# Roots of the variances on ScalarE, scatters of an image in one sequence, and changes at the stages' borders

### What does this kernel compute?

```python
def conv_block(x):
    out = conv1x1(x, w_pre, b_pre)                    # 128 -> 256 channels
    out = dpool(out, sigma)                           # log of a 5x5 Gaussian mean of exp(out), per channel
    out = displace(out, offsets)                      # bilinear shift, per channel
    att = sigmoid(batchnorm(conv1x1(x, w_att, b_att), g_att, be_att))
    out = x + conv1x1(out * att, w_post, b_post)      # 256 -> 128 channels
    return relu(batchnorm(out, g_bn, be_bn))

def attn(n):                                          # n: 16 x 1024 x 128
    return softmax(n @ n.T / sqrt(128)) @ n

def ffn(n):                                           # 16384 tokens
    top_p, top_idx = top_k(softmax(n @ Wr + br), 2)
    weights = top_p / top_p.sum(-1)
    xn = (n - mean(n)) * rsqrt(var(n) + 1e-5)
    h = gelu(einsum(xn * ln_g + ln_b, W1) + b1)       # per expert, 128 -> 512, exact gelu
    y = einsum(h, W2) + b2
    return sum(weights[k] * y[top_idx[k]] for k in range(2))

x = conv_block(x)
t = tokens(x)
t = t + attn(layernorm(t))
t = t + ffn(layernorm(t))
return images(t)
```

### Which lines change?

The reciprocal roots of the two layer norms' variances are made on ScalarE (exponential of minus half the logarithm) instead of with a power on GpSimd; one of them, of the last image, stays on GpSimd. The 16 scatters of an image stand in one sequence. The first quarter of the first group's rows is loaded ahead of the weights, the weights are split first, and the exponentials of sigma come behind the first copy. On VectorE the low half of the second exponential block comes ahead of the next image's statistics. The first experts' block is turned and its weights are taken ahead of the last two context blocks. The second table is made in parts behind the steps 17 to 26 of the experts. One block of experts, 135 instead of 136, is run.

```diff
@@ -49,7 +49,7 @@
 REGION = IMAGES * TOKENS + TOK
 ALL_FULL = IMAGES * TOP * TOKENS // TOK
-FFN_BLOCKS = ALL_FULL + EXPERTS
+FFN_BLOCKS = ALL_FULL + EXPERTS - 1
 EARLY_FULL = EARLY * TOP * TOKENS // TOK
 EARLY_SURE = EARLY_FULL - EXPERTS
@@ -69,7 +69,7 @@
 def blocks_for(n):
 
-    return (max(n + 1, EARLY) * TOP * TOKENS) // TOK + EXPERTS
+    return (max(n + 1, EARLY) * TOP * TOKENS) // TOK + EXPERTS - 1
@@ -551,6 +552,8 @@
         SCATTERS = 16 * TOP * BLOCKS
         TABLE_STEP = IMAGES - 2
+        TABLE_PARTS = (17, 18, 20, 22, 24, 26)
+        assert TABLE_PARTS[0] >= 2 * TURN and TABLE_PARTS[5] < EARLY_SURE - 4
         assert TABLE_STEP >= EARLY + 2
         assert merge_block(MERGED - 1) + SP_AHEAD < FFN_BLOCKS
@@ -613,10 +616,16 @@
                              d["x"][k0:k1].rearrange("b c n -> c b n")).then_inc(done, 16)
 
+            def load_first_rows(y0, y1, done):
+                part = x_sb[:, 0:PER * TOKENS].rearrange("p (b n) -> p b n", n=TOKENS)
+                sp.dma_start(part[:, :, y0 * SIDE:y1 * SIDE],
+                             d["x"][0:PER].rearrange("b c n -> c b n")[:, :, y0 * SIDE:y1 * SIDE]).then_inc(done, 16)
+
+            load_first_rows(0, 8, x_loaded[0])
             sp.dma_start(w_att[:, :], d["w_att"]).then_inc(wts_loaded, 16)
             sp.dma_start(w_pre[:, :], d["w_pre"]).then_inc(wts_loaded, 16)
             sp.dma_start(sigma[:, :], d["sigma"]).then_inc(wts_loaded, 16)
-            load_x(0, 0, PER, x_loaded[0])
+            load_first_rows(8, SIDE, x_reloaded[0])
             sp.dma_start(b_pre[:, :], d["b_pre"]).then_inc(rows_loaded, 16)
             sp.dma_start(off_y[:, :], d["off_y"]).then_inc(rows_loaded, 16)
@@ -718,7 +727,7 @@
             def results_stored(blocks):
                 for r in range(RING):
-                    sp.wait_ge(y_stored[r], 16 * SUB * blocks // RING)
+                    sp.wait_ge(y_stored[r], 16 * SUB * len(range(r, blocks, RING)))
 
             sp.wait_ge(relu_done, IMAGES)
@@ -854,15 +863,9 @@
                     settle(nc.gpsimd)
                     if not spread:
-                        scatter(range(0, 3))
-                if runs(b + 1):
-                    pool.wait_ge(ln1_var_ready, b + 2)
-                    at_least(pool, normed, b + 1)
-                    nc.gpsimd.tensor_tensor(ln1_rstd, ln1_var, half_pow[:, 0:BLOCKS], ALU.pow).then_inc(ln1_pow, 1)
-                if runs(b - 3) and not spread:
-                    scatter(range(3, BLOCKS))
+                        scatter(range(BLOCKS))
                 for j in range(BLOCKS):
-                    if j == 5 and runs(b - 1):
+                    if j == 5 and b == IMAGES:
                         pool.wait_ge(ln2_var_ready, b)
                         nc.gpsimd.tensor_tensor(ln2_roots.rearrange("p a t -> p (a t)"),
@@ -890,15 +893,15 @@
             nc.scalar.preload_act_table_set("natural_log_exp_and_others")
 
-            act.wait_ge(norm_exp, 1)
-            nc.scalar.activation(tmp_row[:, :], sigma[:, :], ACT.Exp).then_inc(norm_exp, 1)
-            nc.scalar.activation(norm[:, :], sigma[:, :], ACT.Exp, scale=4.0).then_inc(norm_exp, 1)
-
-
-
             act.wait_ge(dist_made, 1)
+            act.wait_ge(wts_loaded, 16 * N_WTS)
             for w, parts in ((w_att, w_att_parts), (w_pre, w_pre_parts)):
                 nc.scalar.copy(parts[:, 0, :], w[:, :]).then_inc(w_high, 1)
+
+            def norm_exps():
+                act.wait_ge(norm_exp, 1)
+                nc.scalar.activation(tmp_row[:, :], sigma[:, :], ACT.Exp).then_inc(norm_exp, 1)
+                nc.scalar.activation(norm[:, :], sigma[:, :], ACT.Exp, scale=4.0).then_inc(norm_exp, 1)
 
             def copy_gate(g, t, s):
@@ -912,10 +915,15 @@
                 if isinstance(t, int) and t == 0:
                     act.wait_ge(x_loaded[g], 16)
+                elif g == 0 and not isinstance(t, int):
+                    act.wait_ge(x_reloaded[0], 16)
+                if isinstance(t, int) and t == 0:
                     if g == LATE:
                         act.wait_ge(x_low, LATE * GROUP_TILES)
                 at_least(act, pre_done, g * GROUP_TILES + t - 1)
                 nc.scalar.copy(by_row(parts_of(g)[:, s, 0]), x_rows_of(g, t)).then_inc(x_gathered, 1)
+                if g == 0 and isinstance(t, int) and t == 0:
+                    norm_exps()
                 g, t = behind(g, t, 1)
                 if g >= 0:
@@ -1006,6 +1014,12 @@
                 if isinstance(b, int) and b == -1:
                     relu(0)
+
+                def roots(dst, var, logged, done):
+                    nc.scalar.activation(dst, var, ACT.Ln).then_inc(roots_logged, 1)
+                    act.wait_ge(roots_logged, logged)
+                    nc.scalar.activation(dst, dst, ACT.Exp, scale=-0.5).then_inc(done, 1)
+
                 for j in range(BLOCKS):
                     if runs(b):
@@ -1019,6 +1033,15 @@
                             act.wait_ge(z_turned, 2 * (b - 2) + k + 1)
                             copy(zn_cols[:, k * BANK:(k + 1) * BANK], tp[k], zn_copied)
+                    if j == 2 and runs(h):
+                        act.wait_ge(ln1_var_ready, h + 1)
+                        at_least(act, normed, h)
+                        roots(ln1_rstd, ln1_var, h + 1 + max(h - 2, 0), ln1_pow)
+                    if j == 5 and runs(q) and q < IMAGES - 1:
+                        act.wait_ge(ln2_var_ready, b)
+                        at_least(act, zn_ready, q)
+                        roots(ln2_roots.rearrange("p a t -> p (a t)"), ln2_vars.rearrange("p a t -> p (a t)"),
+                              min(h + 1, IMAGES) + q + 1, ln2_pow)
                     if j == 4 and runs(h):
                         act.wait_ge(normed, h + 1)
@@ -1042,9 +1065,8 @@
 
             def gelus(i, r, runs):
-                if isinstance(i, int) and i == 0:
-                    act.wait_ge(ctx_step, IMAGES * BLOCKS)
-                    nc.scalar.preload_act_table(ACT.Gelu)
+                if i == 0:
+                    act.wait_ge(ctx_step, IMAGES * BLOCKS - 2)
                 q, s, slot = i - 1, (r - 1) % 2, (r - 1) % RING
                 if runs(q):
@@ -1060,6 +1082,9 @@
                         nc.scalar.copy(in_parts[:, r % 2, 0, :], ps[:, 0, (r % 2) * TOK:(r % 2 + 1) * TOK]
                                        ).then_inc(in_high, 1)
+                if i == 0:
+                    act.wait_ge(ctx_step, IMAGES * BLOCKS)
+                    nc.scalar.preload_act_table(ACT.Gelu)
                 merge(i)
@@ -1130,6 +1155,10 @@
 
             dve.wait_ge(wts_loaded, 16 * N_WTS)
+            for k, (w, parts) in enumerate(((w_att, w_att_parts), (w_pre, w_pre_parts))):
+                dve.wait_ge(w_high, k + 1)
+                nc.vector.tensor_tensor(parts[:, 1, :], w[:, :], parts[:, 0, :], ALU.subtract).then_inc(w_split, 1)
+
             link(nc.vector.tensor_tensor(tmp_row[:, :], sigma[:, :], sigma[:, :], ALU.mult))
             link(nc.vector.tensor_scalar(tmp_row[:, :], tmp_row[:, :], EPS, -2.0, ALU.add, ALU.mult))
@@ -1142,10 +1171,6 @@
 
 
-
-            for k, (w, parts) in enumerate(((w_att, w_att_parts), (w_pre, w_pre_parts))):
-                dve.wait_ge(w_high, k + 1)
-                nc.vector.tensor_tensor(parts[:, 1, :], w[:, :], parts[:, 0, :], ALU.subtract).then_inc(w_split, 1)
 
             link(nc.vector.reciprocal(norm[:, :], tmp_row[:, :]))
@@ -1482,16 +1507,18 @@
                     link = linker(dve, choose, (b - 2) * CHOOSE)
                 for j in range(BLOCKS):
+                    if j == 0 and b == IMAGES:
+                        experts(0, 0, lambda q: q >= 0)
                     if j == 0 and runs(b - 2):
                         tail_rows()
                     if j == 7 and runs(b):
                         exps_low(j)
                     if j == 1 and runs(q):
                         add_context()
+                    if j == 1 and runs(b):
+                        exps_low(j)
                     if j == 1 and runs(h):
                         head_norm()
-                    if j == 1 and runs(b):
-                        exps_low(j)
                     if j == 2 and isinstance(b, int) and PEAKS_FROM <= b < PEAKS_FROM + EXPERTS:
                         find_peak(b - PEAKS_FROM)
@@ -1527,9 +1554,8 @@
                     if isinstance(b, int) and b == TABLE_STEP:
                         early_table(j)
-                    woven(b, j, experts)
-                    if isinstance(b, int) and b == IMAGES + 2:
-                        late_table(j)
+                    if j > 0 or b != IMAGES:
+                        woven(b, j, experts)
@@ -1588,7 +1614,7 @@
                                                         ALU.logical_shift_right))
                     link(nc.vector.tensor_copy(seg_ends, seg_ends_i))
-                if j == 1:
+                if j == TABLE_PARTS[1]:
                     nc.vector.tensor_copy(scan(0, 0, EXPERTS), seg_ends[:, 0:EXPERTS])
```

(40 more changed lines are left out.)

### What does the profiler show before the change?

How to read it: one execution, slowest core, us unless ns; L and a number is a source line. 1 busy time by engine, 2 the same in 40 slices (tenths; PEclk the granted TensorE clock), 3 DMA queues, 4 the chain that set the end, 5 groups by cost and what they waited for, 6 DMA issues and landing times.

```text
span 1469.9 us, 35847 instructions
## 1 busy us (share of the span) xinstructions
PE 1362.4 (93%) x11401; PEld 1193.1 (81%) x11401; DVE 1005.3 (68%) x3325; ACT 975.1 (66%) x1823; POOL 953.6 (65%) x889
## 2 busy tenths in 40 slices
PE   6998999998896999999998998888989999999995
PEld 5887999997563777777777876687889999999995
DVE  6886777776575578888888588765444566665663
ACT  4556888885574666666665466565556788877775
POOL 4777888885342126777777377677776656565664
PEclk9998999999897999999999899999999999999998
DMA  7640000002762002112111011122232455544433
GB/s 285 233 185 11 0 0 0 0 0 92 295 200 75 1 2 90 42 45 94 57 39 45 22 37 37 56 84 85 87 117 88 140 189 178 176 124 163 126 116 107
DMA packets 76563, 136.82 MB, mean 93 GB/s; under 512 B 13780, under 2 KB 54236, under 8 KB 76160
## 3 DMA queue, kind: packets, MB, share of 16 engines
q1 hardware_dynamic: 56784, 91.94, 18.9%
q0 software_dynamic: 16896, 34.64, 6.9%
q10 hardware_dynamic: 2736, 8.39, 1.5%
HBM read 72.91 MB, written 63.05 MB: 92 GB/s over the span
## 4 chain that ended last, share of the span: by engine, by line
PE 71%; DVE 13%; issue 5%; ACT 4%; POOL 4%; DMA 2%; DVEq 0%; ACTq 0%; POOLq 0%; SPq 0%
PE ps L1984 14%; PE ps L1966 11%; PE ps L1737 8%; PE ps L1844 8%; PE ps L1822 7%; PE ps L1746 4%; PE ps L1794 4%; PE ps L1753 4%; PE ps L1716 3%; PE ps L1724 2%; DVE maps L1337 2%; PE ps L1786 2%; PE ps L1975 2%; PE ps L1808 2%; PE ps L1885 1%
## 5 line engine op out<-in xcount | busy, mean ns | idle before, releaser
L881 POOL DMA_INDIRECT expert_out<-maps x272 | 282.8, 1040 | 160.0 <-DVE maps L1658 94.9
L1055 ACT ACTIVATE maps<-ps,maps 128x256 f32<-128x256 f32 x544 | 280.3, 571 | 120.2 <-PE ps L1966 119.1
L847 POOL DMA_INDIRECT routed<-maps x256 | 265.1, 1035 | 135.9 <-issue 75.5
L1984 PE MATMUL ps<-x_sb,maps 128*128 x2176 | 267.1, 276 | 5.7 <-ACT maps L1055 3.2
L1984 PEld LDWEIGHTS ps<-x_sb,maps 128*128 128x128 f32 x2176 | 254.6, 192 | 7.8 <-issue 6.8
L1966 PE MATMUL ps<-maps 128*128 128x256 f16 x1632 | 204.4, 276 | 10.7 <-ACT maps L1055 5.5
L1822 PE MATMUL ps<-maps 128*128 128x512 f16 x768 | 189.2, 383 | 1.7 <-DVE maps L1332 1.4
L1966 PEld LDWEIGHTS ps<-maps 128*128 128x128 f16 x1632 | 159.7, 99 | 32.9 <-DVE maps L1651 13.6
L996 ACT ACTIVATE maps<-ps,small 128x1024 f32<-128x1024 f32 x96 | 106.7, 1112 | 90.3 <-PE ps L1822 90.3
L1737 PE MATMUL ps<-x_sb 128*128 128x128 f32 x1024 | 137.6, 278 | 3.9 <-DVE x_sb L1213 3.9
L1844 PEld LDWEIGHTS ps<-maps 128*128 128x128 f32 x1024 | 125.4, 196 | 7.4 <-issue 2.4
(11 more groups left out here) (242 smaller groups left out, 2770.5 us busy)
## 6 DMA issues: line engine op xcount, KB each, us to landing
x_sb<-routed SPq DMA_DIRECT2D x136, 136.0 KB
maps<-expert_out SPq DMA_DIRECT2D x15, 1024.0 KB, 6.2
maps<-gate_conv SPq DMA_DIRECT2D x27, 512.0 KB, 3.4
x_sb<-in_x SPq DMA_DIRECT2D x6, 2048.0 KB, 9.9
gate_conv<-maps SPq DMA_DIRECT2D x16, 512.0 KB, 2.8
gate_conv<-x_sb SPq DMA_DIRECT2D x16, 512.0 KB, 2.6
out<-x_sb ACTq DMA_DIRECT2D x15, 512.0 KB, 5.7
expert_out<-maps POOLq DMA_INDIRECT x272
```

Of the source, the lines that this page charges most:

```text
L847: nc.gpsimd.indirect_dma_start(out=routed, out_offset=bass.IndirectOffsetOnAxis(ap=place_u[:, 1 - s, i:i + 1], axis=0), in_=route_rows[:, ...
L881: nc.gpsimd.indirect_dma_start(out=expert_out, out_offset=bass.IndirectOffsetOnAxis(ap=y_to[:, to, a:a + 1], axis=0), in_=y_rows[:, slot, ...
L1055: nc.scalar.activation(hid[:, s, m, :], up_bank(s, m), ACT.Gelu, bias=biases[:, slot, m:m + 1], scale=biases[:, slot, UP_UNDO:UP_UNDO + 1] ...
L1984: ins = nc.tensor.matmul(ps[:, 1, (s * SUB + a) * P:(s * SUB + a + 1) * P], hid[:, s, m, a * P:(a + 1) * P], w2[:, ds(e, 1), m * P:(m + 1) ...
```

### How long did it take before?

| | us |
|---|---|
| median of 3 runs | 1476.56 |
| lowest, highest | 1473.44, 1478.55 |
| the profiled execution | 1471.75 |
| its span | 1469.9 |
| TensorE busy | 1362.4 (93%) |
| VectorE busy | 1005.3 (68%) |
| ScalarE busy | 975.1 (66%) |
| GpSimd busy | 953.6 (65%) |

### What happened to the run time?

Faster: a run takes 1.2% less time than it did.

| | before | after |
|---|---|---|
| median, us | 1476.5 | 1458.21 |
| lowest to highest, us | 1473.44 to 1478.55 | 1457.47 to 1459.44 |
| the profiled execution, us | 1471.75 | 1458.59 |
| its span, us | 1469.9 | 1456.3 |
| TensorE / VectorE busy, us | 1362.4 / 1005.3 | 1361.1 / 1004.6 |

The ratio is 0.9882 (95% interval 0.9869 to 0.9895): 18.3 us faster, where 17.2 were summed and 1460 us was said. GpSimd lost 82 us of work and ScalarE gained 82, far more than four short activations an image.

A forecast was written before the change was run, and what follows sets the result against it. Priced stage by stage, with TensorE the limit in attention and experts and GpSimd at the border: 4.9 + 7 + 2 + 3.3 = 17.2 us off 1476.6 is 1459.4, said as 1460 us, range 1452 to 1470.

The forecast's parts named there:

- four short activations an image: Roots moved to ScalarE in attention: ScalarE was said to have room for four short activations in each image.
- Start: Start of the kernel: first matmul near 7.7 us instead of 12.58 us, a gain of 4.9 us.
- The step on the split: Start: the weights' split becomes the last thing the first matmul waits for, near 7.7 us.
- That the convolution stage passes the gain on: Convolution stage after the first matmul: it passes on the start's gain of 4.9 us.
- Attention's order: Attention: low half moved ahead of head_norm on VectorE takes 7 us out of TensorE's 9.4 us in 12 waits.
- The fear that only half of attention's gain would show: Attention: the likelier middle case, in which only half of the gain there shows; no separate chance given.
- Roots: Variance to normalise: shorter path with roots on ScalarE, on TensorE's path only at first and VectorE-bound last images; some 2 us.
- Border: Attention to experts: TensorE waits removed, but GpSimd limits with some 92 indirect DMAs, 119 us, count unchanged; gain nothing.
- One block fewer: Experts: one block of 136 goes at a steady TensorE step of 3.32 us; 3.3 us gained.
- The way to slower: Attention: ScalarE's variance wait before the fourth exponential holds TensorE 1.23 us in 16 images, 19.7 us lost; 1488 us; slower 0.04.

### Why was the prediction right, and where steps of it were not?

The main cause of the 18.3 us is the order of two pieces of work on VectorE: the low half of the second exponential block now comes ahead of the next image's statistics. Swapping only these two in the kernel before took 11.3 us off (1465.26 us; 7.4 to 15.1 by the interval); putting only these two back in the changed kernel cost 11.5 us (1469.76 us). TensorE had waited for that half 12 times in the 16 images, 9.4 us in all, because 2.4 us of statistics stood ahead of its 1.23 us; 0.7 us of these waits are left.

The direction and this mechanism were right. That the sum came so near the 18.3 us is in part luck: attention brought some 4 us more than its term, and the roots came to their 2.0 us only because 3.1 us of table loads, which were not in the sum, took away the larger part of what they brought.

- Start, forecast 4.9 us from a first matmul at 7.7 us, with the weights' split as the last thing waited for. The first matmul came at 8.59 us, and with the old start put back the changed kernel took 1462.38 us, so the part is worth 4.2 us. The step on the split failed: the split ended at 6.99 us, and TensorE waited on for GpSimd's subtraction on the first rows, from 7.03 to 8.44 us. The copy of these rows on ScalarE had started only at 6.33 us, behind the copies of the weights. That the convolution stage passes the gain on holds: from the first matmul to its last tile it took 96.6 us on average with the old start and 96.7 with the new one.
- Attention's order, forecast 7 us out of 9.4 us of waits. This term was mis-sized: by the medians it is worth 11.3 to 11.5 us. Of the waits 8.7 us went, not 7. Some 2 us more went from image 10 to 14, where next to no waits for the low half stand: with the new order that stretch took 124.5 us, with the old one put back 126.8. Why it is shorter is not shown. The fear that only half of attention's gain would show did not come true.
- Roots, forecast 2 us in the last images and at the first. With the roots and scatters back on GpSimd the kernel took 1460.24 us, 2.0 us more, but not at these places, so the step had the size right by luck. At the first image the power on GpSimd took 1.67 us on the chain, and logarithm, table load and exponential together 1.71 us; from image 10 to 14 the trace took 124.2 us with the power and 124.5 with the roots on ScalarE. The table loads hid the gain: with one table set for both functions the kernel took 1455.07 us, 5.2 us less than with the power, and its trace is 1.3 us shorter from the first turn of attention to image 0 and 1.6 us shorter from image 10 to 14.
- "ScalarE has room for four short activations an image": this step failed. They came with 62 table loads of 1.283 us, 79.5 us of ScalarE, which went when the set loaded ahead of attention held the logarithm as well as the exponential. TensorE was busy all the same through the middle images, so most of it was hidden; without the loads the kernel took 1455.07 us, so 3.1 us of it were on the path. The Trainium skill says, in "ScalarE activation tables: per-element evaluation and per-set limits" under "What a function is on this engine", that two functions in different sets are one load of 1283 ns apart and two in one set need no switch; both traces agree, 1.28 us for each load and none at the roots with the common set.
- Border, forecast nothing, since some 92 indirect DMAs on GpSimd run one behind the other there. With the early turn, the early weights and the second table put back the kernel took 1459.04 us, 0.8 us more with overlapping ranges, so the forecast of nothing holds. GpSimd ran 92 instructions in 120 us before and after, which fits the reason given, but no run tests it.
- One block fewer, forecast 3.3 us. No run changes it alone. From image 14's routing to the last product the two traces with 136 blocks took 482.7 and 484.0 us, and the one with 135 blocks and the same old border 480.5: 2.1 to 3.5 us.
- The way to slower, ScalarE's exponential held back by the wait for the variance in every image, did not happen: from 560 to 750 us TensorE was busy for 190.00 of 190 us.

The parts, each put back alone, with 3.3 us for the block, add up to 21.8 us, and the change brought 18.3: either they are not independent, or the medians are some tenths of a us to 1 us off each. No run separates the two.

### What carries over to other kernels?

When an engine that is not the limit holds back the limit once in each round, look at what stands ahead of that one instruction on its engine, and move it ahead of work that is needed later: two swapped calls were worth 11.3 us here. Before moving a function to ScalarE, ask which table set is active around it: a pair of functions from two sets cost 2.6 us of loads for 0.4 us of work. And compare stages over several traces where the clock moves: one pair said that the start gained nothing, where five against three traces and the medians said 4 us.

### What did the runs show of the hardware that was not expected?

- TensorE's granted clock fell in some executions and not in others. Between 20 and 66 us it stayed at 1.00 in the traced execution before; in the changed kernel with the old start put back it was 0.91 from 20 to 40 us and 0.84 from 55 to 66 us, where TensorE had waited 2.2 and 2.1 us shortly before, at the end of a chain behind the store of the gate's input, and single tiles took 4.3 to 4.5 us instead of 2.8. The traced execution before had waits of 2.0 and 2.2 us at the same places and kept 1.00. At half the clock (1.2 of 2.4 GHz) that cost about 1.5 us a time.
- A table load in the changed kernel's trace cost ScalarE 1.28 us and no more: the logarithm started 1.30 us after the load in front of it had started, and that load 1.06 us after the start of a cast of 1.04 us. The Trainium skill, "ScalarE: Activation LUTs" under "What ACT_TABLE_LOAD costs", adds a drain of about 1.38 us to every switch; these rows show none, and for this kernel they decide.
